# Graph attention on one core: another block order, other banks and a spread finish for the last pair of tiles

### Which function is being tuned?

```python
q = x @ W_q.T + b_q
k = x @ W_k.T + b_k
v = x @ W_v.T + b_v
z = (q @ k.T) / sqrt(512) * adj
z = where(z == 0, -10000, z)
out = relu(softmax(z, axis=1) @ v)
return layernorm(x + out)          # no scale, no shift
```

### What does the change do?

The last pair's blocks pass exponential, halves, transpose and product in the order 4, 5, 0, 1, 2, 3, 8, 9, 10, 11, 7, 12, 6, 13 instead of 0 to 13; its products are issued four steps behind its factors, without the earlier bound by the ring. The exponentials of its groups go to `probs` instead of the ring `e`. Its outputs and sums build up in banks 0 to 3, which held the scores, and its products wait for all scores to be taken in place of waiting for the pair before to leave banks 4 to 7. The finish of the pair before it is put at other steps: add the shares (0), take out the odd tile (1) and the even one (2), residual, normalise and store of the even tile (3, 4, 5) and of the odd tile (7, 8, 9); before, shares and both take-outs were at step 0. The residual rows of both last tiles are loaded into `adj_ring` after the last scores; before, only those of the last tile were.

```diff
+    IN_ORDER = list(range(STEPS))
+    LAST_PAIR = [4, 5, 0, 1, 2, 3, 8, 9, 10, 11, 7, 12, 6, 13]
+    def factors_of(taken):
+        found = [[] if GROUP_BLOCK.get(i, (None,))[0] == "A21" else [GROUP_BLOCK.get(i, i)] for i in taken]
+        for place, at in enumerate(AT):
+            for later, kind in enumerate(("S1", "S3", "S2", "S4")):
+                found[min(taken.index(at["A12"]) + later, STEPS - 1)].append((kind, place))
+        return [(factor, step) for step, at in enumerate(found) for factor in at]
+    FACTORS, FACTOR_STEP = zip(*factors_of(IN_ORDER))
+    LAST_FACTORS, LAST_FACTOR_STEP = zip(*factors_of(LAST_PAIR))
...
-    LAST_ORDER = [k for k in range(NF) if FACTORS[k] not in (12, 13)] + [FACTORS.index(12), FACTORS.index(13)]
+    LAST_ORDER = sorted(ORDER, key=lambda k: (LAST_FACTOR_STEP[k], LAST_FACTORS[k] == 6, k))
...
         def e_slot(p, kind, place):
             k, block = instance(p, place), SLOT_OF_SUM.get(kind, kind)
+            if p == PAIRS - 1:
+                odd, b = ITEMS[AT[place][block]]
+                return probs[odd][:, columns_of(b)]
...
-                at = [max(PRODUCT_STEP[k] for k in order[:i + 1]) for i in range(NF)]
-                found += [p * NF + k for k, step in zip(order, at) if (p + 1) * STEPS + step == s]
+                steps = [step + LAG_P for step in LAST_FACTOR_STEP] if p == PAIRS - 1 else PRODUCT_STEP
+                found += [p * NF + k for k in order if (p + 1) * STEPS + steps[k] == s]
...
+        def banks_of(p):
+            return bank[0:4] if p == PAIRS - 1 else o_bank + g_bank
+        def bank_used(name):
+            if isinstance(name, int):
+                return ITEMS[name][0]
+            return {"A12": 0, "S4": 0, "A22": 1, "A11": 2, "S1": 2, "S3": 3, "S2": 3}[name[0]]
...
+        def finish_steps(p):
+            if p == PAIRS - 2:
+                return dict(shares=0, take1=1, take0=2, add0=3, norm0=4, store0=5, add1=7, norm1=8, store1=9)
+            return dict(shares=0, take1=0, take0=0, add0=2, norm0=3, store0=4, add1=6, norm1=7, store1=8)
...
-            def load_last_residual():
+            def load_last_residuals():
                 sp.wait_ge(scores_taken, COUNT)
-                t = TILES - 1
-                for first, rows in pieces(t):
-                    sp.dma_start(adj_t[0][first:first + rows, :], x[t * P + first:t * P + first + rows, :]
-                                 ).then_inc(x_tail_loaded, 16)
+                for odd in range(2):
+                    t = TILES - 2 + odd
+                    for first, rows in pieces(t):
+                        sp.dma_start(adj_t[odd][first:first + rows, :], x[t * P + first:t * P + first + rows, :]
+                                     ).then_inc(x_tail_loaded[odd], 16)
...
-                    if t + 1 < TILES - 1:
+                    if t + 1 < TILES - 2:
                         load_residual(t + 1)
...
-                if s % STEPS in GROUP_BLOCK:
+                if s % STEPS in GROUP_BLOCK and p < PAIRS - 1:
                     act.wait_ge(t_built, 16 * len(GROUPS))
...
+                for odd in (1, 0):
+                    if s >= LAG_N and j == steps[f"take{odd}"] and not last:
+                        scale_shares(p, odd)
+                        take_out(p, odd)
...
+                if p == PAIRS - 1:
+                    pe.wait_ge(scores_taken, COUNT)
+                else:
+                    if name == ("A22", 0):
+                        wait(pe, out_taken[1], p)
+                    if name == ("A12", 0):
+                        wait(pe, out_taken[0], p)
+                    if name == ("A11", 0):
+                        wait(pe, sums_copied, 2 * p)
+                    if name == ("S3", 0):
+                        wait(pe, shares_added, 4 * (p - 1) + 2)
```

More of the change, by code:

```diff
@@ L72, in graph_attention_kernel @@
     LAG_F, LAG_E, LAG_P = 1, STEPS, 4
-    FACTOR_STEP_ON = FACTOR_STEP + [STEPS + step for step in FACTOR_STEP[:PT_RING]]
+    FACTOR_STEP_ON = FACTOR_STEP + tuple(STEPS + step for step in FACTOR_STEP[:PT_RING])
     PRODUCT_STEP = [min(FACTOR_STEP[k] + LAG_P, FACTOR_STEP_ON[k + PT_RING]) for k in range(NF)]
@@ L181, in graph_attention_kernel @@
         g_ring = [bank[2], bank[3], bank[0], bank[1]]
-        sum_1, sum_5 = (g_bank[0][:, i * HD:(i + 1) * HD] for i in range(2))
-        sum_7, sum_6 = (g_bank[1][:, i * HD:(i + 1) * HD] for i in range(2))
         left, right = slice(0, HD), slice(HD, D)
@@ L222, in graph_attention_kernel @@
             "probs_ready", "p_high", "p_low", "multiplied", "combined"))
-        t_built, sums_copied, shares_added, x_tail_loaded = (sem(n) for n in (
-            "t_built", "sums_copied", "shares_added", "x_tail_loaded"))
+        t_built, sums_copied, shares_added = (sem(n) for n in (
+            "t_built", "sums_copied", "shares_added"))
+        x_tail_loaded = [sem(f"x_tail_loaded{odd}") for odd in range(2)]
         shares_scaled, out_taken = ([sem(f"{n}{odd}") for odd in range(2)] for n in ("shares_scaled", "out_taken"))
@@ L239, in wait, with taken_in, taken_at, exps_to @@
                 engine.wait_ge(semaphore, value)
+        def taken_in(p):
+            return LAST_PAIR if p == PAIRS - 1 else IN_ORDER
+        def taken_at(s):
+            p, j = divmod(s, STEPS)
+            return p * STEPS + taken_in(p)[j]
+        def exps_to(s):
+            p, j = divmod(s, STEPS)
+            return p * STEPS + taken_in(p).index(j) + 1
+        def names_of(p):
+            return LAST_FACTORS if p == PAIRS - 1 else FACTORS
         def item_of(s):
@@ L277, in factors_at @@
                 return []
-            return [p * NF + k for k in range(NF) if FACTOR_STEP[k] == j]
+            steps = LAST_FACTOR_STEP if p == PAIRS - 1 else FACTOR_STEP
+            return [p * NF + k for k in range(NF) if steps[k] == j]
         def order_of(p):
@@ L298, in factor_of @@
             p, k = divmod(f, NF)
-            return p, FACTORS[k]
+            return p, names_of(p)[k]
         def chunks_of(f):
-            name = FACTORS[f % NF]
+            name = factor_of(f)[1]
             return chunks[ITEMS[name][1]] if isinstance(name, int) else BLK // P
         def factor_index(p, name):
-            return p * NF + FACTORS.index(name)
+            return p * NF + names_of(p).index(name)
         def source_of(f):
@@ L320, in exp_target, with users_of, sums_of @@
             return probs[odd][:, columns_of(b)]
+        def banks_of(p):
[4 more added lines that the diff above has]
+            return {"A12": 0, "S4": 0, "A22": 1, "A11": 2, "S1": 2, "S3": 3, "S2": 3}[name[0]]
+        def users_of(p, which):
+            return [names_of(p)[k] for k in order_of(p) if bank_used(names_of(p)[k]) == which]
+        def sums_of(p):
+            banks = banks_of(p)
+            return banks[2][:, left], banks[2][:, right], banks[3][:, left], banks[3][:, right]
         def pT_of(f):
@@ L457, in sp_step @@
                 p, j = divmod(s - LAG_N, STEPS)
-                if s >= LAG_N and j in (4, 8):
-                    t = 2 * p + (j == 8)
+                steps = finish_steps(p)
+                if s >= LAG_N and j in (steps["store0"], steps["store1"]):
+                    t = 2 * p + (j == steps["store1"])
                     store(t, t % 2)
-                    if t + 1 < TILES - 1:
+                    if t + 1 < TILES - 2:
                         load_residual(t + 1)
                 if s == COUNT + 2:
-                    load_last_residual()
+                    load_last_residuals()
             sp.wait_ge(wv_transposed, KD)
@@ L630, in scale_adj, with exponentials @@
                 copy(own, own, KAPPA).then_inc(adj_scaled, 1)
-            def exponentials(s):
+            def exponentials(taken):
+                s = taken_at(taken)
                 p, odd, b = item_of(s)
@@ L654, in high_half @@
                 if isinstance(name, int):
-                    act.wait_ge(probs_ready, p * STEPS + name + 1)
+                    act.wait_ge(probs_ready, exps_to(p * STEPS + name))
                 elif name[0] in SUM_ORDER:
@@ L658, in high_half @@
                 else:
-                    act.wait_ge(probs_ready, p * STEPS + AT[name[1]][name[0]] + 1)
+                    act.wait_ge(probs_ready, exps_to(p * STEPS + AT[name[1]][name[0]]))
                 if f >= STAGES:
@@ L667, in copy_sums @@
                 wait(act, stored[0], 16 * p)
+                sum_1, sum_5, _, _ = sums_of(p)
                 copy(y[0][:, left], sum_1).then_inc(sums_copied, 1)
@@ L836, in combine @@
                 if kind == "S1":
-                    dve.wait_ge(probs_ready, p * STEPS + AT[place]["A21"] + 1)
+                    dve.wait_ge(probs_ready, exps_to(p * STEPS + AT[place]["A21"]))
                     dve.wait_ge(p_low, factor_index(p, ("A22", place)) + 1)
@@ L855, in add_shares @@
                 dve.wait_ge(multiplied, multiplied_by(factor_index(p, ("S2", len(GROUPS) - 1))))
+                _, _, sum_7, sum_6 = sums_of(p)
```

(55 more changed lines are left out.)

### Where does the old version spend its time?

The page is one execution under the profiler, slowest core; times in us unless marked ns, Lnnn a source line. Parts: engine busy times, 40 slices in busy tenths (PEclk is TensorE's granted clock), DMA queues, the critical chain, the costliest instruction groups (busy, mean ns, idle before and its releaser), DMA issues.

```text
span 1025.6 us, 16417 instructions
## 1 busy us (share of the span) xinstructions
PE 1002.8 (98%) x5914; PEld 581.8 (57%) x5914; DVE 819.1 (80%) x1435; ACT 465.5 (45%) x986; POOL 84.5 (8%) x65
## 2 busy tenths in 40 slices
PE   8999999999999999999999999999999999999984
PEld 4444445456656565566655656556566566565653
DVE  6883776886887978978879787897887978879774
ACT  4653553453445434554345542554435444354440
POOL 0005992000000000000000000000000000000000
PEclk9999999999999999999999999999999999999997
DMA  9960133575566776776657756777666775566564
GB/s 284 194 171 29 49 116 124 134 170 119 139 159 176 144 156 134 163 182 136 151 139 165 185 131 133 159 164 185 124 149 150 175 170 134 134 150 165 133 138 89
DMA packets 330973, 151.28 MB, mean 148 GB/s; under 512 B 290326, under 2 KB 293653, under 8 KB 330892
## 3 DMA queue, kind: packets, MB, share of 16 engines
q1 hardware_dynamic: 328256, 145.49, 61.3%
q10 hardware_dynamic: 2636, 4.75, 1.4%
HBM read 67.08 MB, written 12.58 MB: 78 GB/s over the span
## 4 chain that ended last, share of the span: by engine, by line
PE 94%; DMA 2%; DVE 2%; issue 1%; SPq 1%; ACT 0%; POOL 0%; POOLq 0%; DVEq 0%; ACTq 0%
PE bank L976 19%; PE bank L978 19%; PE bank L977 19%; PE bank L1104 12%; PE bank L1105 12%; PE bank L1103 12%; DMA pT<-stage 1%; DMA xT<-stage 1%; PE bank L1100 1%; DMA adj_ring<-in_L_gnn_W_v_dram 0%; DVE stage L829 0%; SPq L437 0%; DMA x_in<-in_x_dram 0%; SPq L427 0%; DVE row_stats L906 0%
## 5 line engine op out<-in xcount | busy, mean ns | idle before, releaser
L976 PE MATMUL bank<-xT,G 128*128 128x512 f16 (+1 forms) x728 | 264.8, 364 | 0.7 <-ACT probs L621 0.7
L977 PE MATMUL bank<-xT,G 128*128 128x512 f16 (+1 forms) x728 | 264.8, 364 | 0.0
L978 PE MATMUL bank<-xT,G 128*128 128x512 f16 (+1 forms) x728 | 264.8, 364 | 0.0
L1104 PE MATMUL bank<-V,pT 128*128 128x256 f16 (+1 forms) x676 | 212.4, 314 | 0.0
L1105 PE MATMUL bank<-V,pT 128*128 128x256 f16 (+1 forms) x676 | 212.3, 314 | 0.0
L1103 PE MATMUL bank<-V,pT 128*128 128x256 f16 (+1 forms) x650 | 202.5, 312 | 0.1
L807 DVE SCALAR_TENSOR_TENSOR probs<-bank,r_all,adj_ring 128x512 f32<-128x512 f32 (+1 forms) x182 | 129.1, 709 | 76.8 <-PE bank L978 76.0
L530 ACT ACTIVATE stage<-e_all 128x512 f16<-128x512 f32 x182 | 114.3, 629 | 167.8 <-DMA pT<-stage 119.4
L530 ACT ACTIVATE adj_ring<-adj_ring 128x512 f32<-128x512 f32 (+1 forms) x182 | 107.2, 590 | 67.9 <-DMA adj_ring<-in_adj_dram 67.3
L530 ACT ACTIVATE stage<-probs 128x512 f16<-128x512 f32 (+1 forms) x81 | 45.5, 561 | 197.1 <-DMA pT<-stage 196.3
L811 DVE SCALAR_TENSOR_TENSOR probs<-probs 128x512 f32<-128x512 f32 (+1 forms) x182 | 119.9, 659 | 6.2
(11 more groups left out here) (133 smaller groups left out, 1292.9 us busy)
## 6 DMA issues: line engine op xcount, KB each, us to landing
adj_ring<-in_adj_dram SPq DMA_DIRECT2D x150, 256.0 KB, 3.0
x_in<-in_x_dram SPq DMA_DIRECT2D x26, 256.0 KB, 2.8
out_dram<-y SPq DMA_DIRECT2D x25, 256.0 KB, 2.4
G<-g_kept SPq DMA_DIRECT2D x11, 512.0 KB, 4.2
g_kept<-probs SPq DMA_DIRECT2D x5, 1024.0 KB, 4.3
pT<-stage SPq DMA_TRANSPOSE x260, 2.8
adj_ring<-in_adj_dram SPq DMA_DIRECT2D x25, 127.5 KB, 2.6
T<-in_x_dram ACTq DMA_DIRECT2D x8, 256.0 KB, 2.9
```

What stands on the lines that cost most here:

```text
L976: nc.tensor.matmul(dst, lhs[0], rhs[0], start=(j == 0), stop=False)
L977: nc.tensor.matmul(dst, lhs[0], rhs[1], start=False, stop=False)
L978: return nc.tensor.matmul(dst, lhs[1], rhs[0], start=False, stop=(j == n - 1))
L1104: nc.tensor.matmul(target, own[:, 0, i, :], values[:, i, 1, :], start=False, stop=False)
```

### How fast was the old version?

| what | value |
|---|---|
| median of 3 runs | 1027.96 us (1027.28 to 1028.04) |
| the profiled execution's own time | 1027.82 us |
| span of its profile | 1025.6 us |
| TensorE (PE) busy | 1002.8 us, 98% |
| VectorE (DVE) busy | 819.1 us, 80% |
| ScalarE (ACT) busy | 465.5 us, 45% |
| mean granted TensorE clock | 0.994 |
| last score matmul | ends at about 963.6 us |
| chain that ended last | PE 94%, DMA 2%, DVE 2%, issue 1%, SyncE's queue 1% |

### What did the forecast say?

The end was taken to follow S2's last product through VectorE's closing chain. Waits 7.5, clock 2.7 and order 1.3 made at most 11.5 us; less 3 us of waits, 8.5, giving 1019.5 us, from 1015.5 to 1024.0.

### Faster or slower?

Run time stayed within half a per cent, down by 0.42%.

The median went from 1027.13 us (1025.57 to 1028.04, 8 runs) to 1022.66 us (1021.46 to 1025.39, 8 runs): 4.47 us less, a ratio of 0.9958 with a 95% interval of 0.9946 to 0.9971. The profiled execution took 1022.2 us.

A forecast was written before the change was run, and what follows sets the result against it.

The forecast's parts named there:

- The end moves with S2's last product: Tail on VectorE: closing adds start at 1011.80 when S2's product is done, so the end follows that product.
- The sum for S2, 8.5 us: S2's last product earlier: at most 7.5 + 2.7 + 1.3 = 11.5 us, less 3 us left for waits.
- TensorE's waits: After the last scores: 4.0 us twice for a transposed factor, 2.3 one more, 1.2 take-out; 7.5 us, 3 left.
- The loss to the lower clock: Last ten microseconds of products, clock granted at 0.64 and 0.68: an estimated 2.7 us lost on TensorE's work.
- the forecast's 1.3 us of products moved behind S2: S2 moves ahead of 5.2 us of TensorE work at full clock, where it was ahead of 3.9 us.
- The clock came back: TensorE after its longest gap: the 2.7 us lost at 0.64 and 0.68 was counted as gain.
- VectorE's wait for the residual: VectorE's 2.95 us wait keeps its two-step gap and holds low halves behind it; counted against the change.
- The order as a source of the gain: Last pair: two plain blocks first, twice the TensorE work per transpose; S2 ahead of 5.2 us of work, was 3.9.
- The banks and the spread of the finish: Own banks remove the 1.2 us take-out wait; the spread lets VectorE do low halves between finish parts.
- The early loads: SyncE's queue: three loads early in it add a microsecond, as part of the way to a slower result.
- the case for slower: Finish pieces delay the last factors like the lump, gap and lower clock return, loads add: 1029 us; slower's chance 0.05.
- The stretch from the adds to the end stays as it is: VectorE's closing chain from 1011.80 to 1025.6: 13.8 us, in which it hardly waits.

### Why was the prediction right about the direction and half right about the size?

The main cause of the outcome: the change brought the product of the group sum S2, the last one that VectorE's closing adds need, 7.2 us forward, from 47.3 to 40.1 us behind the start of VectorE's work on the last score block (called the take below). But the end followed only 4.8 us, because ScalarE's copy of the last pair's sums into `y` then waited for the store of the pair before's odd tile, which stood behind seven transposes in SyncE's queue. The adds started 2.70 us behind S2's product, where they had started 0.11 us behind it. With the last pair's rows in other memory, so that no copy waits for a store, the adds again started 0.11 us behind the product, and the tail (from the take to the end) was 3.1 us shorter in its profile, which is of the fastest of six executions. The times show less of that: 0.9948 of the kernel before against the change's 0.9958, with intervals that overlap. The timed gain of the change was 4.47 us, from 1027.13 to 1022.66 us; 8.5 us had been forecast, as 1019.5 us from 1015.5 to 1024.0.

- **The end moves with S2's last product: this is the step that failed.** It held before, when the adds were released by TensorE at 1011.80. But they need two things, the product and the copies, and the second copy ended at 1006.80, only 5.0 us ahead, after a wait for that same store. So no more than 5.0 us could reach the end unless the store moved too, and 4.6 us did. Four kernels, the changed one and those with the spread undone, with the order undone, and with both banks and spread undone, show the adds released by that copy, 0.9 to 2.7 us behind S2's product.
- **The sum for S2, 8.5 us, was mis-sized by 1.3 us.** It measured 7.2. TensorE's waits fell from 7.5 to 3.9 us where 3 were to be left; 0.25 us of the 3.9 comes behind S2's product, so the waits gave 3.85 us of a forecast 4.5. The loss to the lower clock, forecast as 2.7 us, was counted up to 1015 us, but S2's product ended at 1011.69. The 24 matmuls of the two last sums kept TensorE busy for 4.67 us there (first row), and 12 such take 1.48 us in the changed kernel (second row), so by these rows an estimated 1.7 us of the loss lay ahead of S2. With the forecast's 1.3 us of products moved behind S2 this makes some 6.9 of the 7.2 us; the rest is not accounted for.

```profile
1005.50:1011.69 6.19, 4.67 (x25) 3.16 (x26) 0.00 (x0) 0.38 (x1) 0.00 (x0) 0.57 0.61 149
```

```profile
1002.18:1003.66 1.48, 1.48 (x13) 1.08 (x11) 0.00 (x0) 0.00 (x0) 0.00 (x0) 1.00 0.79 180
```

- **The clock came back: right.** It was granted as 1.00 from 1000 to 1010 us, where it had been 0.64 and 0.68 (stretches with both levels, 1.2 and 2.4 GHz, in them) behind a wait of 2.48 us that ended at 1005.51. This agrees with the Trainium skill (TensorE: Matmul & The Clock Gate, the part on the clock gate), by which the clock falls back after TensorE has idled. Not every wait was followed by a fall: after one of 2.34 us that ended at 983.33 the kernel before had 1.00 from 985 to 990 us.
- **VectorE's wait for the residual, which was to stay at 2.95 us: wrong.** It shrank to 0.85 us.
- **The order as a source of the gain: wrong on top of the other parts.** It was to help by two plain blocks first and by more work behind S2. With the blocks in the old order and the rest of the change kept, S2's product came 0.6 us earlier and TensorE waited 0.7 us in place of 3.9; the kernel took 0.9939 of the time before, no worse than the change's 0.9958. The new order leaves 5.2 us of products behind S2 where the old one, so cut, leaves 2.6, and it pays that back with 3.2 us more of waits for transposes. A likely reason, argued from the rows only: it puts the group factors in one run, with 1.3 us of TensorE work to each, about what the queue takes to issue one transpose (1.26 us), while the old order mixes in plain blocks of 2.6 us each. The order is not worthless by itself: with banks and spread as they were before, it brought S2's product from 44.5 to 41.7 us behind the take and the end from 58.3 to 56.3, in time from 0.9986 of the kernel before to 0.9965. The banks and the spread in the old order brought S2's product from 44.5 to 39.5. So these are two ways to much the same gain and not two terms of a sum.
- **The banks and the spread of the finish: right as far as they go, but not needed together.** The wait of 1.2 us for a take-out went away. With the finish in one lump again the kernel kept the whole gain (0.9948). With banks and spread both as before and the new order kept, the first plain block waited 4.0 us for the take-out, and 0.9965 was still reached. In the changed kernel and in those with the spread, the order, or banks and spread undone, S2's product ends within 2.3 us of one another (39.5 to 41.7 us behind the take), and the wait for the store levelled the rest.
- **The early loads, priced at a microsecond in the case for slower: not seen as a loss.** The three took 1.52 us of the queue from 971.77, 0.47 us more than the two of before. With order, banks and spread all undone, S2's product was still 2.8 us earlier than before and the time 0.9986 of it (0.9976 to 0.9996). What is left there is the early load of both residuals, the exponentials in `probs`, and products four steps behind their factors. TensorE waited 5.2 us there in place of 7.5, and its granted clock stayed at 1.00 up to 1010 us. One row of it is plain: before, a residual load stood between the store and the last three transposes in the queue, and it is gone. Which of the three parts brings how much was not separated.
- **The stretch from the adds to the end stays as it is: right**, 13.6 us against 13.8.

Three cautions on reading. The ends of matmuls in these rows are modelled; the Trainium skill says the same (Perfetto Trace Analysis, on the tensor engine's instruction), and the trace bears the model out here, as the adds start 0.11 us behind the modelled end in three kernels (the one before, the one with the last pair's rows in other memory, and the one with order, banks and spread all undone). The timed intervals of the experiments, 0.2 to 0.5% wide, overlap: the order of these kernels rests on the tail of their traces, counted from the take of the last score, one profile each. And the lower clock is not the same in every execution: of 19 executions of the kernel before on one chip, the eight with a mean granted clock of 0.993 or 0.994 took a median of 1028.0 us and the five with 0.997 one of 1025.1. The profile before has 0.994, so some executions may have had less clock to win back than it shows; no trace of one was kept.

### What carries over to other kernels?

Before an engine's wait is priced as gain, list all that its next instruction needs and when each of them came: the time between the last and the last but one is the most that can be gained as long as the latter does not move, here 5.0 us, and it could be read from the profile before. In a tail look for buffers that the last stage shares with the stage before it: the store that frees them may be queued behind work that is not in a hurry. A part of a change should be undone alone and also tried alone, as the two answer different questions: the new order was not missed when it was undone, and yet brought S2's product 2.8 us forward where banks and spread were as before.

### What did the runs show of the hardware?

In the changed kernel a transposing DMA held SyncE's queue longer than the plain ones beside it. There, between 970 and 1005 us (durations as least, median, most in ns) it took a median of 1.26 us to issue, while a plain load or store at that time took 0.41 and 0.58 us:

```profile
L486 SPq DMA_TRANSPOSE pT<-stage x19: 1217/1259/2282, 969.1 to 1002.4; - x19
```

```profile
992.17 0.58 SPq L476 DMA_DIRECT2D out_dram<-y  x1
992.80 0.41 SPq L415 DMA_DIRECT2D x_in<-in_x_dram  x1
```

A plain one is not always that short: one store took 1.57 us to issue in the kernel before, and one 1.46 us in the kernel with order, banks and spread undone. At the median the 20 transposes of a pair (260 in 13 pairs) are 25 us of a tail of 56 us, and the store here waited its turn behind seven of them. The Trainium skill (DMA: Bandwidth & Descriptors, rules for kernel authors) says that spreading DMAs over several issuing engines brings no bandwidth and only saves issue time; issue time is what was short here, but no run issued the store from another engine.
